# GNN on one core: the lower weight products of the matrix build go to GpSimd, VectorE reads its number rows from PSUM

## Chip, cores and metric

One core of a Trainium2 chip runs the whole program. The metric is the device time of one execution in microseconds. The engines are named as in the profile: PE is TensorE's matrix product, PEld its weight load, DVE is VectorE, ACT is ScalarE, POOL is GpSimd, SP is SyncE.

## The reference

A graph network with 3125 nodes of 128 features and 103125 directed edges, sorted by destination. Four layers follow each other, each with a residual and a layer norm. Two kinds of sum over edges stand in them: a plain sum (every edge counts 1) and a weighted sum.

```python
agg = segment_sum(x[src], dst, num_segments=x.shape[0])               # layers 0, 1 (twice), 3
neigh = zeros_like(h).at[dst].add(norm[:, None] * h[src])             # layer 2, four steps
norm = dinv[src] * dinv[dst] * edge_weight
x = _layernorm(x + _L0_gnn_ref(x, edge_index, ...), axis=-1)          # and so for each layer
```

The kernel makes dense matrices of both sums once ("the build") and multiplies by them afterwards: counts (edges from node a to node b, in fp16) and weights (the sum of those edges' weights, in fp32).

## The kernel before

Everything runs in one program with an instruction stream written by hand for each engine, ordered by semaphores.

**Records.** Up to about 57 us the edges of each destination are gathered into 64 slots (63 edges and the node itself), and four numbers of each slot are kept in fp16: two digits of the source node (`hi`, 0 to 124, and `lo`, 0 to 25), and the weight in two parts, `w1` (upper) and `w2` (lower, the rest of the fp32 weight). PE turns them (`record_rows`, L1404), and ACT writes them to the arrays `hi_c`, `lo_c` and `w_c` (`record_columns`); `col_ok` counts its 16 banks. The last four of these banks lie in PSUM bank 6.

**Build.** The destinations are worked in 13 pairs of blocks (`PAIRS`), a pair having 126 tiles (`T`) of 128 slots. For each tile a large one-hot of `hi` (128 wide) and a small one of `lo` (26 wide, `LO`) are made. A small one-hot has three planes in `hot_lo`: the plain one, and its products with `w1` and `w2`. PE multiplies the large by the small ones into PSUM (L1723): one product for counts and upper part together, and one that adds the lower part.

- VectorE, `produce(q, u)`: a pair is made in three steps of 42 tiles (`STEP_AT` = 0, 42, 84, 126), each with three instructions: the plain small one-hot (L816, 1092 elements), the large one-hot (L818, 5376), both products at once (L822, 2184). L816 and L818 compare a row of numbers (`iota_lo`, `iota_hi`, in SBUF) with the codes. Each step has one buffer, so L816 waits for PE (`sums_ok`) to have finished the step's last unit of the pair before. `hots_ok` counts finished steps.
- PE, `chunk(q, odd)`: a pair is 15 units, units 0 to 7 of 8 tiles (the last of 7), units 8 to 14 of 9, with four matmuls a tile. A unit uses two PSUM banks, and three units have room (banks 0 to 5), so a unit waits for `weights_out` of three units earlier. At `T` = 0, 42, 63 and 84 PE also waits for `hots_ok`. Ahead of units 3, 5, 9, 11 and 13 stand ten matmuls (a "lump", L1696) that apply the counts of the pair before to the input. PE's loop body is units 8 to 14 of a pair, then units 0 to 7 of the next.
- ACT, `leave`: a unit leaves PSUM by two instructions, counts (L1274) and weights (L1275), into `stg_c` and `stg_w`; after unit 13 also the lump's sum (L1280). SP stores these from there to DRAM.
- GpSimd: one memset of `stg_c[0][:, 0]` (L598), for which PE waits before its first unit (`blank_ok`), and then nothing until `sums_ok` says that the build is over.

The first pair has no units 0 to 7: VectorE begins with tiles 63 to 83, then tiles 84 to 125, then pair 1.

**After the build** (from about 250 us) PE multiplies by the matrices, streamed from DRAM (L1594 counts, L1601 weights). The diff touches nothing there.

Of the kernel before, what the change touches and what calls it, by code (L numbers as in the profile page):

```python
# [23 lines left out]
F16 = mybir.dt.float16  # L24
# [3 lines left out]
ALU = mybir.AluOpType  # L28
# [74 lines left out]
def build_program(nc, x, edge_pairs, edge_w, dst_blocks, edge_feats, w, out):  # L103

    ctx = ExitStack()
    with ctx:
# [3 lines left out]
        def sem(name):  # L110
            return ctx.enter_context(nc.semaphore(name))
# [171 lines left out]

        def record_bank(b, n):

            return ps[:, b % 4, 0:n * TPC] if b < 12 else ps[:, 6, (b - 12) * TPC:(b - 12 + n) * TPC]

        def first_bank(q, general):

            return 6 + q if q < 2 and not general else 2 + q % 2  # L290

        consts = sem("consts")
        x_in = sem("x_in")
# [31 lines left out]
        dinv_out = sem("dinv_out")  # L325
        dinv_in = sem("dinv_in")
        rows_in = sem("rows_in")
        wm_ok = sem("wm_ok")
        w1_ok = sem("w1_ok")
        squares_ok = sem("squares_ok")  # L330
# [199 lines left out]
        def _(pool):  # L530
# [63 lines left out]

            def fast():

                pool.wait_ge(rec_ok, RECS)
                nc.gpsimd.memset(stg_c[0][:, 0], 0.0).then_inc(blank_ok, 1)  # L598
                pool.wait_ge(sums_ok, UNITS * PAIRS + SUMS_PAD)
                feats_v = edge_feats.rearrange("(a b) t -> a (b t)", b=SLOTS)  # L600

                def gather(c):
                    nc.gpsimd.indirect_dma_start(attrs[c % 3].rearrange("p s t -> p (s t)"), None, feats_v,  # L603
                                                 bass.IndirectOffsetOnAxis(ptr8[:, c:c + 1], 1)).then_inc(attrs_in[c % 3], 16)

                def own_of(r, g):

                    i, n = item_no[(r, g, 0)], chunks_of(g)
                    slot = ring_c[(i + RING // 2) % RING][0:NP]
                    pool.wait_ge(slot_in[i % RING], 16 * (i // RING + 1))  # L610
                    return slot.rearrange("p c k n -> p (c k) n")[:, GROUP_AT[g]:GROUP_AT[g] + (n - 1) * (NC + 1) + 1:NC + 1, :]

                def ones(n):
                    return ident16[0:NP, 0:NP].unsqueeze(1).to_broadcast([NP, n, NP])

                def make_own(j, r, g):

                    n = chunks_of(g)
                    more = own_block[j % 2][:, 0:n, :]
                    nc.gpsimd.tensor_tensor(more, ones(n), own_more[:, GROUP_AT[g]:GROUP_AT[g] + n].unsqueeze(2)  # L620
                                            .to_broadcast([NP, n, NP]), ALU.mult).then_inc(own_ok, 1)

                def add_own(j, r, g):

                    block = own_of(r, g)
                    pool.wait_ge(own_ok, j + 1)
                    nc.gpsimd.tensor_tensor(block, block, own_block[j % 2][:, 0:chunks_of(g), :], ALU.add).then_inc(own_in, 1)  # L627

                def split_rows(g):

                    cs = slice(GROUP_AT[g], GROUP_AT[g + 1])
                    pool.wait_ge(v_ready, g + 1)
                    nc.gpsimd.tensor_copy(parts(1)[:, 0, cs, :], Xn[:, cs, :]).then_inc(high_ok, 1)
                    pool.wait_ge(high_ok, g + 1)
                    nc.gpsimd.tensor_tensor(parts(1)[:, 1, cs, :], Xn[:, cs, :], parts(1)[:, 0, cs, :],
                                            ALU.subtract).then_inc(parts_ready, 1)

                for c in range(3):
                    gather(c)
                pool.wait_ge(deg_ok, 1)  # L640
                make_own(0, 1, 0)
                for g in range(4):
                    split_rows(g)
                add_own(0, 1, 0)
                make_own(1, 1, 1)
                split_rows(4)
                split_rows(5)
                add_own(1, 1, 1)
                split_rows(6)
                for j, (r, g) in enumerate((r, g) for r in (1, 2) for g in range(GROUPS)):  # L650
                    if j >= 2:
                        make_own(j, r, g)
                        add_own(j, r, g)
                for c in range(3, NC):
                    pool.wait_ge(attrs_ok, c - 2)
                    gather(c)
                for g in range(GROUPS):
                    block = own_of(7, g)
                    nc.gpsimd.tensor_tensor(block, block, ones(chunks_of(g)), ALU.subtract).then_inc(own_in, 1)
# [5 lines left out]
        def _(dve):  # L665
# [136 lines left out]
            def produce(q, u, first=0):  # L802

                def code(cols, wide):
                    n = cols.shape[2]
                    return cols.rearrange("p q t j -> p (q t) j").unsqueeze(2).to_broadcast([128, n, wide // 2, 2])

                def numbers(row, n, wide):
                    return row.rearrange("p (a j) -> p a j", j=2).unsqueeze(1).to_broadcast([128, n, wide // 2, 2])

                t0, n = max(first, STEP_AT[u]), STEP_AT[u + 1] - max(first, STEP_AT[u])
                e = slice(t0 - STEP_AT[u], t0 - STEP_AT[u] + n)
                eq = hot_lo[u][:, 0, e, :]
                if not first:
                    dve.wait_ge(sums_ok, UNITS * q + UNITS_TO[u] - UNITS + SUMS_PAD)
                v.tensor_tensor(eq.rearrange("p t (a j) -> p t a j", j=2), numbers(iota_lo, n, LO),  # L816
                                code(lo_c[:, bass.ds(q, 1), t0:t0 + n, :], LO), ALU.is_equal).then_inc(eq_ok, 1)
                v.tensor_tensor(hot_hi[u][:, e, :].rearrange("p t (a j) -> p t a j", j=2), numbers(iota_hi, n, 128),  # L818
                                code(hi_c[:, bass.ds(q, 1), t0:t0 + n, :], 128), ALU.is_equal)
                dve.wait_ge(eq_ok, STEPS * q + u + 1)  # L820
                both = w_c[:, bass.ds(q, 1), t0:t0 + n, :, :].rearrange("p q t k j -> p (q t k) j")
                v.tensor_tensor(hot_lo[u][:, 1:3, e, :].rearrange("p k t m -> p t k m"),  # L822
                                eq.unsqueeze(2).to_broadcast([128, n, 2, LO]),
                                both.unsqueeze(2).to_broadcast([128, 2 * n, LO // 2, 2]), ALU.mult).then_inc(hots_ok, 1)


            lns = [0]
# [222 lines left out]

            def fast():
                dve.wait_ge(iotas, 1)
                dve.wait_ge(col_ok, 4)
                dve.sem_inc(eq_ok, 1)
                dve.sem_inc(hots_ok, 1)
# [316 lines left out]
        def _(pe):  # L1372
# [307 lines left out]
            def fast():  # L1680
# [21 lines left out]
                def chunk(q, odd):  # L1702
                    counts = (stg_all[0:NP, bass.ds((q + 1) % 2, 1), 0:STG_C // 2].bitcast(F16)
                              .rearrange("p a (j k t) -> p (a j) k t", j=2, k=NC))
                    for u in range(UNITS_OF[0], UNITS) if odd else range(0, UNITS_OF[0]):
                        if u == LUMP_AT[0]:
                            pe.wait_ge(counts_out, UNITS * q)
                        if u in LUMP_AT:
                            k0 = KCH * LUMP_AT.index(u)
                            sum_counts(q - 1, counts, range(k0, k0 + KCH))  # L1710
                        if u == NO_UNITS + 1:
                            pe.wait_ge(col_ok, 12)
                        pe.wait_ge(weights_out, UNITS * q + u - SLOTS3 + 1 + OUT_PAD)
                        bank = 2 * (u % SLOTS3)
                        for T in range(UNIT_AT[u], UNIT_AT[u + 1]):
                            step = sum(T >= a for a in STEP_AT) - 1
                            if T == STEP_AT[step] or T == TPC:
                                pe.wait_ge(hots_ok, STEPS * q + step + 1)
                            o, e = 2 * LO * (T - UNIT_AT[u]), T - STEP_AT[step]
                            for a, z in ((0, 2), (2, 3)):  # L1720
                                for j in range(2):
                                    rows = slice(SLOTS * j, SLOTS * j + SLOTS)
                                    ins = t.matmul(ps[:, bank + j, o + (LO if a else 0):o + 2 * LO], hot_hi[step][rows, e, :],  # L1723
                                                   hot_lo[step][rows, a:z, e, :],
                                                   start=(T == UNIT_AT[u] and not a), stop=False, skip_group_check=True)
                        ins.then_inc(sums_ok, 1)
# [129 lines left out]
```

## Time and profile before

| | us |
|---|---|
| median of three runs | 1073.33 (1070.99 to 1074.55) |
| profiled execution, its own time | 1075.03 |
| its span, first to last instruction | 1073.2 |
| PE busy | 1000.5 (93%) |
| DVE busy | 510.1 (48%) |
| ACT busy | 283.4 (26%) |
| POOL busy | 100.1 (9%) |

The mean granted clock of TensorE was 0.992 of full speed. The busy shares are of the whole span; the build is the stretch from about 57 to 250 us, and the change lies in it. A matmul counts as busy while it is in a pipeline, so PE at 93% is not PE at its peak.

### The profile page before, as it was taken

The page shows a single profiled execution, that of the slowest core. Times are in us where ns is not written, and L with a number is a line of the kernel's source. Part 1 is how long each engine was busy: PE and PEld are TensorE (multiplying, and loading weights), DVE is VectorE, ACT ScalarE, POOL GpSimd, SP SyncE. Part 2 cuts the span into 40 slices and gives each one's busy share as a digit, 9 for nine tenths or more (in the row PEclk, how much of TensorE's full clock was granted, in tenths as well). Part 3 has the DMA queues.
Part 4 walks back from the last instruction along what each step waited for, and adds up shares of the span by engine and source line. Part 5 has one row for each costly group of instructions (what it writes and reads, how often), then busy time and mean ns, then how long its engine had stood idle before and what let it go on. Part 6 is the DMA issues. An engine that isn't in the chain of part 4 may idle for free.

```text
span 1073.2 us, 24684 instructions
## 1 busy us (share of the span) xinstructions
PE 1000.5 (93%) x10246; PEld 595.3 (55%) x10246; DVE 510.1 (48%) x1033; ACT 283.4 (26%) x575; POOL 100.1 (9%) x122
## 2 busy tenths in 40 slices
PE   0379999999999999999999999999999999999997
PEld 0367777777546556444465444564445644447454
DVE  7889999993322244211242332242233434345344
ACT  0879999996200011100000000000000001112100
POOL 4610000003321200000000000000000000000100
PEclk9989999999999999999999999999999999999999
DMA  8326887889898847887669786598765897745951
GB/s 259 78 93 279 346 328 320 336 328 358 262 379 340 316 184 286 335 329 264 232 244 419 283 313 246 194 406 335 304 236 209 354 384 268 310 152 206 418 214 34
DMA packets 55970, 299.99 MB, mean 280 GB/s; under 512 B 7456, under 2 KB 10546, under 8 KB 52339
## 3 DMA queue, kind: packets, MB, share of 16 engines
q1 hardware_dynamic: 52576, 289.65, 70.1%
q0 software_dynamic: 3344, 9.67, 2.8%
q8 instruction: 32, 0.52, 0.2%
q14 instruction: 18, 0.15, 0.0%
HBM read 236.45 MB, written 62.86 MB: 279 GB/s over the span
## 4 chain that ended last, share of the span: by engine, by line
PE 88%; issue 3%; ACT 3%; POOL 2%; DVE 2%; DMA 1%; ACTq 0%; SPq 0%; DVEq 0%; POOLq 0%
PE ps L1601 49%; PE ps L1594 19%; PE ps L1696 7%; PE ps L1723 6%; PE ps L1513 2%; PE ps L1557 2%; PE ps L1544 2%; POOL arena L563 2%; ACT arena L1275 1%; ACT arena L1274 1%; DMA edge_table<-arena 1%; PE ps L1452 0%; DMA arena<-in_edge_w 0%; DMA arena<-edge_table,ptr 0%; PE ps L1739 0%
## 5 line engine op out<-in xcount | busy, mean ns | idle before, releaser
L1601 PE MATMUL ps<-arena 125*128 125x500 f32 (+2 forms) x700 | 267.8, 537 | 0.0
L1601 PE MATMUL ps<-arena,parts_even 125*128 125x500 f32 (+2 forms) x700 | 267.5, 537 | 0.0
L1601 PEld LDWEIGHTS ps<-arena,parts_even 125*128 125x128 f32 x700 | 130.5, 188 | 125.8 <-issue 111.3
L1601 PEld LDWEIGHTS ps<-arena 125*128 125x128 f32 x700 | 130.3, 188 | 124.8 <-issue 110.4
L978 DVE TENSOR_TENSOR arena<-ps,arena 128x500 f32<-128x500 f32 (+2 forms) x28 | 17.4, 623 | 296.8 <-PE ps L1601 296.8
L1359 ACT ACTIVATE arena<-arena,bcol 128x500 f32<-128x500 f32 (+2 forms) x28 | 18.7, 667 | 482.4 <-DVE arena L981 482.4
L1594 PE MATMUL ps<-arena 125*128 125x500 f16 (+3 forms) x700 | 137.3, 352 | 1.0 <-POOL arena L627 0.8
L1274 ACT ACTIVATE arena<-ps 128x450 f16<-128x450 f32 (+1 forms) x187 | 116.7, 624 | 13.2 <-PE ps L1723 13.2
L1723 PE MATMUL ps<-arena 64*128 64x52 f16 (+1 forms) x6300 | 98.1, 177 | 17.9 <-ACT arena L1275 14.3
L818 DVE TENSOR_TENSOR arena<-arena 128x5376 f16<-128x5376 f16 (+1 forms) x38 | 110.8, 2917 | 0.0
L1275 ACT ACTIVATE arena<-ps 128x450 f32<-128x450 f32 (+1 forms) x187 | 110.2, 589 | 0.0
L1723 PEld LDWEIGHTS ps<-arena 64*128 64x128 f16 x6300 | 87.6, 93 | 35.6 <-ACT arena L1275 17.4
L1594 PEld LDWEIGHTS ps<-arena 125*128 125x128 f16 (+1 forms) x700 | 66.8, 96 | 66.6 <-issue 1.5
L603 POOL DMA_INDIRECT arena<-in_edge_feats,ptr x25 | 23.6, 945 | 664.2 <-DVE S L1032 472.8
L1696 PE MATMUL ps<-arena,parts_even 125*128 x630 | 80.1, 273 | 2.9 <-issue 2.9
L1594 PE MATMUL ps<-arena,parts_even 125*128 125x500 f16 (+3 forms) x350 | 69.3, 352 | 0.0
L1696 PEld LDWEIGHTS ps<-arena,parts_even 125*128 125x128 f16 x630 | 56.1, 97 | 11.3 <-issue 3.2
L901 DVE SCALAR_TENSOR_TENSOR arena<-ps,inv_n,brow 125x128 f32<-125x128 f32 x50 | 14.2, 345 | 78.6 <-PE ps L1513 78.6
L1594 PEld LDWEIGHTS ps<-arena,parts_even 125*128 125x128 f16 (+1 forms) x350 | 33.5, 96 | 31.7 <-issue 0.5
L822 DVE TENSOR_TENSOR arena<-arena 128x2184 f16<-128x2184 f16 (+1 forms) x38 | 48.5, 1276 | 0.0
L1351 ACT ACTIVATE arena<-ps 128x500 f32<-128x500 f32 (+2 forms) x21 | 11.4, 542 | 104.7 <-PE ps L1594 104.7
L1364 ACT ACTIVATE std<-mv,eps_col 125x4 f32<-125x4 f32 (+2 forms) x21 | 6.2, 297 | 119.8 <-DVE mv L834 119.8
(189 smaller groups left out, 724.7 us busy)
## 6 DMA issues: line engine op xcount, KB each, us to landing
arena<-weight_mats SPq DMA_DIRECT2D x20, 3250.0 KB, 11.7
arena<-weight_mats SPq DMA_DIRECT2D x20, 3000.0 KB, 10.1
arena<-count_mats SPq DMA_DIRECT2D x15, 3125.0 KB, 17.7
weight_mats<-arena SPq DMA_DIRECT2D x25, 1562.5 KB, 8.0
count_mats<-arena SPq DMA_DIRECT2D x25, 781.2 KB, 3.7
arena<-weight_mats SPq DMA_DIRECT2D x4, 2437.5 KB, 8.7
arena<-weight_mats SPq DMA_DIRECT2D x4, 2250.0 KB, 8.0
arena<-count_mats SPq DMA_DIRECT2D x3, 2343.8 KB, 14.0
```

What stands on the lines that cost most here:

```text
L563: nc.gpsimd.indirect_dma_start(sdw[:, c].rearrange("p s t -> p (s t)"), None, table_v, bass.IndirectOffsetOnAxis(ptr3[:, c:c + 1], 1)).the ...
L603: nc.gpsimd.indirect_dma_start(attrs[c % 3].rearrange("p s t -> p (s t)"), None, feats_v, bass.IndirectOffsetOnAxis(ptr8[:, c:c + 1], 1)). ...
L818: v.tensor_tensor(hot_hi[u][:, e, :].rearrange("p t (a j) -> p t a j", j=2), numbers(iota_hi, n, 128), code(hi_c[:, bass.ds(q, 1), t0:t0 + ...
L822: v.tensor_tensor(hot_lo[u][:, 1:3, e, :].rearrange("p k t m -> p t k m"), eq.unsqueeze(2).to_broadcast([128, n, 2, LO]), both.unsqueeze(2 ...
L1274: s.activation(halves(stg_c), sums_of(u, 0), ACT.Copy).then_inc(counts_out, 1)
L1275: s.activation(halves(stg_w), sums_of(u, 1), ACT.Copy).then_inc(weights_out, 1)
L1513: ins = t.matmul(o, a, b[:, :], start=(i == 0 and not (general and r == 7)), stop=(i == len(terms) - 1), skip_group_check=(general and r = ...
L1544: t.matmul(ps[:, 4 + q % 2, 0:z - a], WT["L2_W"][:, :], XT[:, a:z], start=True, stop=True).then_inc(s2_done, 1)
L1594: ins = t.matmul(o, lhs, rhs, start=(not loop and k == 0 and j == 0), stop=(not loop and k == NC - 1 and j == 1))
L1601: ins = t.matmul(o, xs[:, k, :], rhs, start=(k == 0), stop=(k == NC - 1))
L1696: ins = t.matmul(o, parts_even[:, j, k, :], counts[:, :, k, :], start=(k == 0 and j == 0), stop=(k == NC - 1 and j == 1), skip_group_check ...
L1723: ins = t.matmul(ps[:, bank + j, o + (LO if a else 0):o + 2 * LO], hot_hi[step][rows, e, :], hot_lo[step][rows, a:z, e, :], start=(T == UN ...
```

## The change

The product of the plain small one-hot with the lower weight part `w2` moves from VectorE to GpSimd: one instruction for each step (`second_weights`), 38 in all, with a new semaphore `lowest_ok` that PE waits for beside `hots_ok`. VectorE's third instruction halves to the product with `w1`. The two number rows are copied once to PSUM bank 6 (`hi_numbers`, `lo_numbers`), and VectorE's two comparisons read them there; for this VectorE waits until the input's transposes have left banks 6 and 7 (`xt0_ok`), and the last four banks of `record_rows` move to bank 7. GpSimd does the first step's product before its memset. PE's wait for `col_ok` goes from 12 to 16 and ahead of the lump.

```diff
+        hi_numbers = ps[:, 6, 384:448].bitcast(F16)
+        lo_numbers = ps[:, 6, 448:448 + LO // 2].bitcast(F16)
...
             def fast():
 
+                def second_weights(q, u, first=0):
+
+                    t0, n = max(first, STEP_AT[u]), STEP_AT[u + 1] - max(first, STEP_AT[u])
+                    e = slice(t0 - STEP_AT[u], t0 - STEP_AT[u] + n)
+                    pool.wait_ge(eq_ok, STEPS * q + u + 1)
+                    nc.gpsimd.tensor_tensor(hot_lo[u][:, 2, e, :], hot_lo[u][:, 0, e, :],
+                                            w_c[:, q, t0:t0 + n, 1, 0].unsqueeze(2).to_broadcast([128, n, LO]),
+                                            ALU.mult).then_inc(lowest_ok, 1)
+
+                pool.sem_inc(lowest_ok, 1)
+                second_weights(0, 1, TPC)
                 pool.wait_ge(rec_ok, RECS)
                 nc.gpsimd.memset(stg_c[0][:, 0], 0.0).then_inc(blank_ok, 1)
+                second_weights(0, 2)
+                pool.wait_ge(col_ok, 16)
+                for q in range(1, PAIRS):
+                    for u in range(STEPS):
+                        second_weights(q, u)
...
-                v.tensor_tensor(eq.rearrange("p t (a j) -> p t a j", j=2), numbers(iota_lo, n, LO),
+                v.tensor_tensor(eq.rearrange("p t (a j) -> p t a j", j=2), numbers(lo_numbers, n, LO),
                                 code(lo_c[:, bass.ds(q, 1), t0:t0 + n, :], LO), ALU.is_equal).then_inc(eq_ok, 1)
-                v.tensor_tensor(hot_hi[u][:, e, :].rearrange("p t (a j) -> p t a j", j=2), numbers(iota_hi, n, 128),
+                v.tensor_tensor(hot_hi[u][:, e, :].rearrange("p t (a j) -> p t a j", j=2), numbers(hi_numbers, n, 128),
                                 code(hi_c[:, bass.ds(q, 1), t0:t0 + n, :], 128), ALU.is_equal)
                 dve.wait_ge(eq_ok, STEPS * q + u + 1)
-                both = w_c[:, bass.ds(q, 1), t0:t0 + n, :, :].rearrange("p q t k j -> p (q t k) j")
-                v.tensor_tensor(hot_lo[u][:, 1:3, e, :].rearrange("p k t m -> p t k m"),
-                                eq.unsqueeze(2).to_broadcast([128, n, 2, LO]),
-                                both.unsqueeze(2).to_broadcast([128, 2 * n, LO // 2, 2]), ALU.mult).then_inc(hots_ok, 1)
+                v.tensor_tensor(hot_lo[u][:, 1, e, :].rearrange("p t (a j) -> p t a j", j=2),
+                                eq.rearrange("p t (a j) -> p t a j", j=2),
+                                code(w_c[:, bass.ds(q, 1), t0:t0 + n, 0, :], LO), ALU.mult).then_inc(hots_ok, 1)
...
                 dve.wait_ge(iotas, 1)
+                dve.wait_ge(xt0_ok, GROUPS)
+                v.tensor_copy(ps[:, 6, 384:448], at(116200, 128, [64]))
+                link(v.tensor_copy(ps[:, 6, 448:448 + LO // 2], at(116456, 128, [LO // 2])))
                 dve.wait_ge(col_ok, 4)
...
+                        if u == NO_UNITS + 1:
+                            pe.wait_ge(col_ok, 16)
                         if u in LUMP_AT:
...
-                        if u == NO_UNITS + 1:
-                            pe.wait_ge(col_ok, 12)
...
                             if T == STEP_AT[step] or T == TPC:
                                 pe.wait_ge(hots_ok, STEPS * q + step + 1)
+                                pe.wait_ge(lowest_ok, STEPS * q + step + 1)
```

## Rows read from the trace of the kernel before

**Rows 1.** Window of two pairs: busy us (instructions) of each engine, clock, DMA, GB/s.
```profile
138.20:167.30 29.10, 26.66 (x1110) 22.69 (x1109) 28.44 (x19) 27.98 (x64) 0.00 (x0) 1.00 0.81 330
```

**Rows 2.** Chain that ended last, 138 to 168 us: shares; start, us, what.
```profile
by line: PE ps L1696 41.9%; PE ps L1723 35.1%; issue 9.2%; ACT arena L1275 7.0%; ACT arena L1274 4.8%; ACTq L1273 0.7%; ACT x_buf L1280 0.5%; ACTq L1280 0.4%; ACTq L1297 0.3%; ACTq L1287 0.1%; ACTq L1288 0.1%
...
149.38 0.05 issue
149.43 0.56 PE ps L1723 x32
...
154.25 0.53 ACT arena L1275
154.78 0.13 issue
154.91 0.62 PE ps L1723 x36
```

**Rows 3.** Timeline of VectorE in the same pair: start, us, instruction, idle before.
```profile
152.30 1.29 DVE L822 TENSOR_TENSOR arena<-arena 128x2184 f16<-128x2184 f16 x1
153.93 0.73 DVE L816 TENSOR_TENSOR arena<-arena 128x1092 f16<-128x1092 f16 x1 [0.33 <-PE ps L1723]
...
157.44 1.29 DVE L822 TENSOR_TENSOR arena<-arena 128x2184 f16<-128x2184 f16 x1
```

**Rows 4.** Timeline of PE's weight loads, same pair.
```profile
156.64 0.97 PEld L1723 LDWEIGHTS ps<-arena 64*128 64x128 f16 x72 [0.21 <-ACT arena L1275]
...
158.82 0.97 PEld L1723 LDWEIGHTS ps<-arena 64*128 64x128 f16 x72 [0.21 <-issue]
```

**Rows 5.** Groups of VectorE by form: shape, count, busy us, mean ns, idle.
```profile
L924 DVE SCALAR_TENSOR_TENSOR arena<-arena,x_buf 125x512 f32<-125x512 f32 x5 | 3.5, 692 | 0.2
L1008 DVE TENSOR_TENSOR arena<-ps,brow 125x512 f32<-125x512 f32 x5 | 3.5, 692 | 16.6 <-PE ps L1513 16.6
```

**Rows 6.** Groups of GpSimd by form.
```profile
L620 POOL TENSOR_TENSOR arena<-ident,own_more 125x500 f16<-125x500 f16 x10 | 10.4, 1043 | 0.0
L620 POOL TENSOR_TENSOR arena<-ident,own_more 125x250 f16<-125x250 f16 x2 | 1.2, 604 | 0.0
```

**Rows 7.** Timeline of VectorE and GpSimd, 301 to 315 us.
```profile
301.65 1.13 DVE L901 SCALAR_TENSOR_TENSOR arena<-ps,inv_n,brow 125x128 f32<-125x128 f32 x4 [8.67 <-PE ps L1513]
302.35 1.07 POOL L627 TENSOR_TENSOR arena<-arena 125x500 f16<-125x500 f16 x1 [5.60 <-DMA arena<-count_mats]
303.37 1.20 POOL L620 TENSOR_TENSOR arena<-ident,own_more 125x500 f16<-125x500 f16 x1
303.73 1.12 DVE L854 CAST parts_even<-arena 125x512 f16<-125x512 f32 x1
...
313.18 1.12 DVE L901 SCALAR_TENSOR_TENSOR arena<-ps,inv_n,brow 125x128 f32<-125x128 f32 x4 [7.60 <-PE ps L1513]
...
314.81 0.43 DVE L854 CAST parts_even<-arena 125x512 f16<-125x512 f32 x1
```

**Rows 8.** Timeline of the build's start, 56 to 65 us.
```profile
56.17 2.70 POOL L598 MEMSET arena<- 128x3125 f16 x1 [7.62 <-DVE mode L798]
...
57.04 0.44 DVE L816 TENSOR_TENSOR arena<-arena 128x546 f16<-128x546 f16 x1 [1.08 <-issue]
...
60.23 0.62 PE L1723 MATMUL ps<-arena 64*128 64x52 f16 x36 [1.35 <-DVE arena L822]
...
64.36 0.46 PE L1723 MATMUL ps<-arena 64*128 64x52 f16 x24 [1.63 <-DVE arena L822]
```

**Rows 9.** Chain that ended last, 75 to 86 us.
```profile
75.70 2.89 issue
...
81.61 2.20 PE ps L1696 x10
...
84.95 1.18 PE ps L1696 x10
```

**Rows 10.** Window behind that stall: the columns of group 1.
```profile
78.00:79.00 1.00, 0.40 (x5) 0.19 (x7) 0.45 (x1) 0.00 (x0) 0.00 (x0) 0.50 0.06 25
```

More of the change, by code:

```diff
@@ L284, in record_bank @@
         def record_bank(b, n):
-            return ps[:, b % 4, 0:n * TPC] if b < 12 else ps[:, 6, (b - 12) * TPC:(b - 12 + n) * TPC]
+            return ps[:, b % 4, 0:n * TPC] if b < 12 else ps[:, SUM_BANK, (b - 12) * TPC:(b - 12 + n) * TPC]
         def first_bank(q, general):
             return 6 + q if q < 2 and not general else 2 + q % 2
+        hi_numbers = ps[:, 6, 384:448].bitcast(F16)
+        lo_numbers = ps[:, 6, 448:448 + LO // 2].bitcast(F16)
         consts = sem("consts")
@@ L327, in build_program @@
         rows_in = sem("rows_in")
+        lowest_ok = sem("lowest_ok")
         wm_ok = sem("wm_ok")
```

## The prediction

> **What bounds the kernel now.** I read the windows of the build first, then the chain that ended last in one pair, then VectorE's and PE's timelines of that pair, and last the build's start. The windows show three engines close to full: in 29.10 us, which hold 1110 matmuls and so two pairs (2 x (504 + 50) = 1108), VectorE is busy 28.44 us, ScalarE 27.98 and PE 26.66 [rows 1]. A pair thus takes 14.55 us. VectorE is the fullest and the one that the change relieves, so busy shares promise a gain. The chain says otherwise: between 138 and 168 us it runs over PE's matmuls (77%) and ScalarE's two copies (12%), with not one piece on VectorE [rows 2]. PE fills a unit's banks, ScalarE empties them, and PE waits for that: the copy that begins at 154.25 us releases PE at 154.91, the start of unit 8, and another copy releases unit 2 at 149.43 [rows 2].
>
> The reader should check that VectorE is really ahead. Its step that ends at 153.59 us (152.30 + 1.29) is step 2 of the pair; PE comes to tile 84 in the run that starts at 156.64, after 48 of 72 loads, at 156.64 + 48 x 0.0135 = 157.29 us. That is 3.7 us after the step was ready [rows 3, 4]. The next step (step 0 of the pair after) ends at 158.73, when PE has not yet begun the run of 158.82, units 11 and 12 of the old pair, and units 13 and 14 follow before it is needed [rows 3, 4]. And VectorE itself stands 0.33 us a pair waiting for PE to free a buffer [rows 3]. It is full because it has just as much work as the loop lasts, not because the loop waits for it.
>
> **The change, part by part.**
>
> *VectorE's third instruction.* 2184 elements took 1.29 us and 1092 took 0.73 (L816) [rows 3], so 0.56 / 1092 = 0.51 ns an element and about 0.17 us fixed. Halving it saves 0.56 us a step, 1.7 us a pair. Since PE finds its one-hots 3.7 us early, this buys nothing in the loop: VectorE's wait for PE grows from 0.33 to about 2 us. Cover: it would cost time again only if VectorE's three steps came to over 14.55 us.
>
> *The comparisons with a row in PSUM.* No row shows an fp16 two-input operation that reads PSUM. Lower bound: unchanged, 0.73 and about 2.9 us (from the end of L816, 154.66, to the start of L822, 157.44) [rows 3]. Upper bound: one element at a time, as in fp32, where 512 elements take 692 ns, or 0.17 + 512 x 1.02 [rows 5]. The two comparisons have 6468 elements, so 6468 x 0.51 = 3.3 us a step more. In fp32 the row with an operand in PSUM (L1008) and the one with both in SBUF (L924) take the same 692 ns [rows 5]; PSUM alone cost nothing there, and I take the lower bound. The Trainium skill, "VectorE: DVE Perf Modes", section "The perf-mode tier table", speaks against the change: it gives a two-tensor operation half the rate once any operand is in PSUM, while "Vector Engine (DVE) Microarchitecture Reference", section 5.1, ties the doubled rate to 2-byte operands with unit steps, whatever the memory. By the first the sum would be that of rival A, by the second the one made here; no row of this trace decides between them.
>
> *GpSimd's multiply.* 500 fp16 elements with a broadcast operand took 1043 ns and 250 took 604 [rows 6]: 1.76 ns an element and 0.165 us fixed. 1092 elements: 2.08 us, three times a pair 6.3 us of 14.55. It starts when L816 ends and runs beside the large comparison, which lasts about 2.8 us more; so it is done 0.7 us before VectorE's last product, and PE's second wait is met earlier than its first.
>
> *Do the two engines block each other?* Where GpSimd's 1.20 us operation ran (303.37 to 304.57), VectorE's cast out of SBUF took 1.12 us instead of 0.43; where GpSimd's operation of 302.35 ran, VectorE's four L901, with an operand in PSUM, took 1.13 against 1.12 undisturbed [rows 7]. The changed comparisons are of the second kind. Bounds: nothing, or GpSimd's whole 2.08 us a step. I take nothing, as both rows point there.
>
> *PE's second wait.* Four more a pair, at tiles 0, 42, 63, 84. A wait that is already met costs nothing seen: 72 loads with a `hots_ok` wait in their middle (units 9 and 10) and 72 without (11 and 12) both take 0.97 us [rows 4]. A wait behind one that has just been released is paid: PE starts 0.05 us after ScalarE's release at unit 2, with one wait, and 0.13 at unit 8, with two [rows 2]. So the third wait at unit 8 adds about 0.08 us (bounds 0 and 0.13), on the chain, in 12 pairs: 1.0 us (0 to 1.6).
>
> *The start.* VectorE adds a wait, met by then, and two small copies: some 0.4 us by the 0.44 of L816's small form [rows 8]. GpSimd's memset started at 56.17 and released PE long before its start at 60.23. Now a multiply stands ahead of it: the plain one-hot is done at 57.04 + 0.4 + 0.44 = 57.9; 546 elements take 0.165 + 546 x 1.76 ns = 1.13 us, to 59.1; the memset's 2.70 brings 61.8. PE starts between that and 1.35 us later (60.23 less 58.87, the old memset's end, rounded); I take 0.4: 62.2. It had 60.23 to 64.36 for the tiles up to 83, of which 1.63 was waiting: 2.5 us of work. So it comes to tile 84 at 64.7, 0.3 later than before (0 to 1.3) [rows 8]. By then VectorE's step 2 (0.4 later, 0.28 and 0.56 shorter) and GpSimd's second multiply (61.8 + 2.1 = 63.9) are ready: behind VectorE's lateness came PE's, and now only PE's counts.
>
> *The clock.* PE idles from about 58.9 to 62.2, some 3.3 us. A stall of 2.89 us, at 75.70, left it at half the clock (0.50, 1.2 GHz) [rows 9, 10], where ten matmuls of a lump took 2.20 us, and 1.18 again afterwards [rows 9]. I expect the longer idle time to do the same here, and take one lump at half clock: 1.0 us (0, if the clock holds; 2.5 with two lumps, 2.0, and about 0.5 for the small matmuls).
>
> *Nothing else.* The `col_ok` wait is met (62.2 is after ScalarE's last record copy, which precedes its first unit). Bank 7 for bank 6 in the records changes no order. GpSimd's queue was empty until the build's end, and no DMA of its own stands behind the new waits.
>
> *Sum.* 1.0 + 0.3 + 1.0 = 2.3 us: the profiled execution's span goes from 1073.2 to 1075.5, its own time (1.8 more than the span) from 1075.03 to 1077.3, and the median of 1073.33, which I use, to 1075.6.
>
> **The rivals.**
>
> *A: PSUM halves VectorE's rate.* A step takes 4.8 us now (one L822's start to the next, 5.14, less the wait of 0.33 [rows 3]); it grows by 3.3 and shrinks by 0.56 to 7.5, a pair takes 22.6 us, VectorE binds, and 12 pairs give 12 x (22.6 - 14.55) = 97 us: 1170. It decides from 4.85 us a step, where VectorE fills the pair. For it: no fp16 row with PSUM. Against: rows 5. Chance 0.08.
>
> *B: GpSimd blocks VectorE, or is much slower than L620.* If the comparison and the multiply exclude each other, a step is 4.8 - 0.56 + 2.08 = 6.3, a pair 19.0, and 12 x 4.4 = 53 us more: 1126. It decides when the blocked time exceeds 0.6 us a step (4.85 less 4.24). For it: the cast in rows 7. Against: L901 there. Chance 0.06.
>
> *C: VectorE did bind, and the loop shortens (faster).* Then the next bound is ScalarE's 27.98 of 29.10 [rows 1]: 0.56 us a pair, 12 pairs, -6.7 us and 1066.6, or with the terms of the start 1068. Its place would be a wait for `hots_ok` in the loop; it decides if PE meets any unfinished step. For it: VectorE's 98%. Against: the chain and 3.7 us of lead. Chance 0.05.
>
> *D: the first-pass stall moves.* The 2.89 us at 75.70, between two matmuls with no semaphore, looks like PE's program being fetched the first time; new instructions shift what is fetched when. Gone, it and the half clock after it (1.0 for the lump) give back 3.9: 1071.7. Chance 0.06.
>
> **How the numbers follow.** The forecast, PE's chain with small terms, has 0.75. Its own range: nothing added and the stall partly gone, down to 1071; 1.6 + 1.3 + 2.5 = 5.4 above, 1078.7, and the spread of the median (1.2) makes 1080. A and B (0.14) lie above; of C and D (0.11) the lower end takes in most at 1069. So 1069 to 1080. A measurement of this kernel can tell about 0.3%, 3.2 us, from no change. Of the forecast a quarter (0.19) comes out above +3.2, the clock's and the start's upper bounds together; slower is 0.19 + 0.14 = 0.33, faster C and a part of D, 0.08, and same the rest, 0.59.
>
> **What the changed profile would show.** Right: the two comparisons keep 0.73 and about 2.9 us; VectorE's third instruction 0.73; VectorE idle about 2 us a pair, released by PE; GpSimd's instructions about 2.1 us each; a pair of 14.6 us, the chain still on PE and ScalarE, and 0.2 us of issue at unit 8 instead of 0.13; PE's first L1723 near 62.2, and a window at clock 0.50 behind it. Wrong: PE released in the loop by L822's successor or by GpSimd, a pair away from 14.6 us by over 0.2, or PE starting at 60.2 as before.

## The result and the profile after

The changed kernel takes 1078.18 us (median of six runs, 1076.74 to 1079.46) against 1073.33: ratio 1.0049 [1.0033, 1.0065]. It is slower, by 4.85 us between the medians and by 5.3 (3.5 to 7.0) as the ratio has it. Ratios here and below stand with their 95% interval; they leave out one execution of 4567 us, of the kernel before without its wait at unit 8, over four times as long as any other. The profiled execution has an own time of 1078.18, a span of 1076.1 and a mean clock of 0.989. Its lines: L836 and L838 are VectorE's comparisons, L841 its product with `w1`, L606 GpSimd's multiply, L613 the memset, L1746 the build's matmuls, L1718 the lump, L1296 and L1297 ScalarE's copies, L1302 the lump's sum.

The same window of 29.10 us as in [rows 1], with the same columns:

```profile
138.20:167.30 29.10, 26.56 (x1109) 22.62 (x1107) 24.98 (x19) 27.75 (x63) 12.19 (x6) 1.00 0.80 326
```

VectorE has lost 3.5 us of work and GpSimd has gained 12.2, yet PE and ScalarE did no more in the same time. The chain of that stretch (shares; start, us, what) answers to [rows 2]:

```profile
by line: PE ps L1718 41.6%; PE ps L1746 35.0%; issue 9.2%; ACT arena L1297 6.9%; ACT arena L1296 4.8%; ACT x_buf L1302 1.2%; ACTq L1295 0.7%; ACTq L1302 0.4%; ACTq L1319 0.3%; ACTq L1309 0.1%; ACTq L1310 0.1%
...
141.64 0.52 ACT arena L1297
142.16 0.23 issue
142.39 0.62 PE ps L1746 x27
...
156.27 0.53 ACT arena L1297
156.80 0.23 issue
157.03 0.62 PE ps L1746 x27
```

PE and ScalarE still set the pair, VectorE still has no piece. ScalarE releases unit 8 at 142.16 and at 156.80, 14.64 us apart, where [rows 1] gave 14.55; the issue time there is 0.23 us where [rows 2] had 0.13. VectorE's timeline of that pair, and GpSimd's (start, us, instruction, idle before):

```profile
149.71 0.73 DVE L836 TENSOR_TENSOR arena<-ps,arena 128x1092 f16<-128x1092 f16 x1
150.35 2.95 DVE L838 TENSOR_TENSOR arena<-ps,arena 128x5376 f16<-128x5376 f16 x1
153.22 0.72 DVE L841 TENSOR_TENSOR arena<-arena 128x1092 f16<-128x1092 f16 x1
155.95 0.73 DVE L836 TENSOR_TENSOR arena<-ps,arena 128x1092 f16<-128x1092 f16 x1 [2.02 <-PE ps L1746]
```

```profile
150.51 2.03 POOL L606 TENSOR_TENSOR arena<-arena 128x1092 f16<-128x1092 f16 x1 [2.23 <-DVE arena L836]
```

Against [rows 3]: the third instruction takes 0.72 us instead of 1.29, and the wait for PE 2.02 instead of 0.33. GpSimd is done at 152.54, 0.68 us before L841 starts. Over the whole kernel (groups by form: count, busy us, mean ns, idle):

```profile
L838 DVE TENSOR_TENSOR arena<-ps,arena 128x5376 f16<-128x5376 f16 x37 | 109.1, 2948 | 0.0
L841 DVE TENSOR_TENSOR arena<-arena 128x1092 f16<-128x1092 f16 x37 | 27.0, 731 | 0.0
L836 DVE TENSOR_TENSOR arena<-ps,arena 128x1092 f16<-128x1092 f16 x37 | 26.8, 724 | 27.5 <-PE ps L1746 26.9
```

With a row in PSUM the comparisons take 724 and 2948 ns. With the row in SBUF, in the kernel before, the same view gives 725 and 2954:

```profile
L818 DVE TENSOR_TENSOR arena<-arena 128x5376 f16<-128x5376 f16 x37 | 109.3, 2954 | 0.0
L816 DVE TENSOR_TENSOR arena<-arena 128x1092 f16<-128x1092 f16 x37 | 26.8, 725 | 5.9 <-PE ps L1723 5.9
```

The start, which answers to [rows 8], in the timelines of GpSimd, VectorE and PE:

```profile
57.15 1.11 POOL L606 TENSOR_TENSOR arena<-arena 128x546 f16<-128x546 f16 x1 [9.07 <-DVE arena L836]
...
58.20 2.70 POOL L613 MEMSET arena<- 128x3125 f16 x1
...
60.86 2.02 POOL L606 TENSOR_TENSOR arena<-arena 128x1092 f16<-128x1092 f16 x1
...
61.46 0.69 PE L1746 MATMUL ps<-arena 64*128 64x52 f16 x36 [2.47 <-POOL arena L613]
...
62.08 2.26 PE L1718 MATMUL ps<-arena,parts_even 125*128 x10
...
62.29 1.18 DVE L841 TENSOR_TENSOR arena<-arena 128x1092 f16<-128x1092 f16 x1
```

PE now waits for the memset, which stands behind the first multiply, and its first lump takes 2.26 us. Two windows of 2 us (columns as in [rows 1]; the clock is the third number from the end) and pieces of the chain behind them, which answer to [rows 9]:

```profile
62.00:64.00 2.00, 2.00 (x19) 1.36 (x13) 2.00 (x3) 1.05 (x2) 0.89 (x1) 0.50 0.00 0
72.00:74.00 2.00, 1.93 (x46) 1.59 (x46) 2.00 (x2) 1.99 (x5) 1.54 (x1) 0.51 0.82 331
```

```profile
71.14 0.94 issue
72.07 0.88 PE ps L1746 x34
72.95 2.20 PE ps L1718 x10
...
77.11 2.76 issue
...
83.30 2.20 PE ps L1718 x10
...
88.75 1.18 PE ps L1718 x10
```

Three lumps ran at half clock (0.50, 1.2 GHz) where [rows 9] have one: behind the wait for the memset, behind an issue piece of 0.94 us, and behind the first-pass stall, 2.76 us here and 2.89 in [rows 9]. The second is not the change's alone: a second profile of the kernel before has an issue piece of 0.83 us at 70.27 and then a lump of 2.20.

**Where the time went.** The record phase ends up to 1.5 us earlier or later from one execution to another, so I count from the end of an instruction that all kernels have just ahead of the build, VectorE's last one on `degr`. "First matmul" is the build's, "store" is SP's first issue of a store of counts, "lump" is the lump of pair 1 ahead of unit 13 (at 88.75 above), "loop" runs from there to PE's first matmul after the build's loop.

| profiled execution | own time | first matmul | store | store to lump | loop |
|---|---|---|---|---|---|
| before | 1075.03 | 4.27 | 14.84 | 16.34 | 163.19 |
| before, second profile | 1076.46 | 4.70 | 14.84 | 16.88 | 163.2 |
| before, third profile | 1074.75 | 5.20 | 14.85 | 16.02 | 163.2 |
| after | 1078.18 | 6.39 | 16.51 | 17.17 | 164.36 |
| after, second profile | 1075.67 | 6.39 | 16.48 | 14.39 | 164.37 |

Two terms repeat in every profile: the loop is 1.2 us longer and the first store comes 1.65 us later, 2.85 in all. What lies between the store and the lump holds the stall, and it differs by 2.8 us between two executions of the same changed kernel.

The traces point to what PE waits for in the stall. The page lists a DMA queue of instructions, q8, with 32 packets of about 16 KB. In all 14 profiles of this document PE goes on 1.4 to 1.7 us after one of these packets has ended: in the kernel before the packet ends at 77.02 us and PE goes on at 78.59, in the two profiles of the changed kernel at 78.22 and 79.87, and at 75.47 and 77.19. The packet begins 1.5 us before the shortest stall (0.91) and 1.5 us into the longest (3.95). So the stall is most likely a piece of PE's program that comes late, as rival D supposed; no experiment moved the packet by itself, and what brings it earlier or later stays open. The shorter piece of 0.94 us ends the same way, 1.4 us after a packet.

### The profile page after: what moved, and what is told of

The parts are those of the page before. It is cut to its first block, busy times and chain, and to the rows that moved or that the text cites. A ratio compares the mean times of both kernels' runs of the same rounds, so it can differ in the third digit from the quotient of the medians.

```text
span 1076.1 us, 24777 instructions
## 1 busy us (share of the span) xinstructions
PE 1006.3 (94%) x10246; PEld 599.5 (56%) x10246; DVE 490.1 (46%) x1035; ACT 283.6 (26%) x575; POOL 175.9 (16%) x160
## 4 chain that ended last, share of the span: by engine, by line
PE 89%; ACT 3%; issue 3%; DVE 2%; POOL 2%; DMA 1%; ACTq 0%; SPq 0%; DVEq 0%; POOLq 0%
PE ps L1623 49%; PE ps L1616 19%; PE ps L1718 7%; PE ps L1746 6%; PE ps L1535 2%; PE ps L1579 2%; PE ps L1566 2%; ACT arena L1297 1%; POOL arena L567 1%; ACT arena L1296 1%; DMA edge_table<-arena 0%; DMA arena<-in_edge_w 0%; PE ps L1474 0%; DMA arena<-edge_table,ptr 0%; PE ps L1762 0%
## 5 line engine op out<-in xcount | busy, mean ns | idle before, releaser
L1296 ACT ACTIVATE arena<-ps 128x450 f16<-128x450 f32 (+1 forms) x187 | 115.9, 620 | 16.6 <-PE ps L1746 15.6
L1746 PE MATMUL ps<-arena 64*128 64x52 f16 (+1 forms) x6300 | 98.9, 177 | 17.9 <-ACT arena L1297 12.8
L838 DVE TENSOR_TENSOR arena<-ps,arena 128x5376 f16<-128x5376 f16 (+1 forms) x38 | 110.6, 2911 | 0.0
L1297 ACT ACTIVATE arena<-ps 128x450 f32<-128x450 f32 (+1 forms) x187 | 109.2, 584 | 0.0
L1746 PEld LDWEIGHTS ps<-arena 64*128 64x128 f16 x6300 | 88.6, 93 | 35.8 <-issue 21.4
L606 POOL TENSOR_TENSOR arena<-arena 128x1092 f16<-128x1092 f16 (+1 forms) x38 | 76.3, 2008 | 113.5 <-DVE arena L836 113.5
L1718 PE MATMUL ps<-arena,parts_even 125*128 x630 | 82.2, 277 | 2.8 <-issue 2.8
L1718 PEld LDWEIGHTS ps<-arena,parts_even 125*128 125x128 f16 x630 | 56.9, 99 | 11.9 <-issue 3.0
L836 DVE TENSOR_TENSOR arena<-ps,arena 128x1092 f16<-128x1092 f16 (+1 forms) x38 | 27.2, 717 | 27.7 <-PE ps L1746 26.9
L1426 PE MATMUL ps<-ident,arena 125*128 125x63 f16 x200 | 10.4, 233 | 31.2 <-DVEq L768 31.1
```

The source lines that it names most:

```text
L606: nc.gpsimd.tensor_tensor(hot_lo[u][:, 2, e, :], hot_lo[u][:, 0, e, :], w_c[:, q, t0:t0 + n, 1, 0].unsqueeze(2).to_broadcast([128, n, LO]) ...
L1296: s.activation(halves(stg_c), sums_of(u, 0), ACT.Copy).then_inc(counts_out, 1)
L1297: s.activation(halves(stg_w), sums_of(u, 1), ACT.Copy).then_inc(weights_out, 1)
L1718: ins = t.matmul(o, parts_even[:, j, k, :], counts[:, :, k, :], start=(k == 0 and j == 0), stop=(k == NC - 1 and j == 1), skip_group_check ...
```

## The experiments

Each ratio is to runs of the kernel before that stood beside the experiment; their medians are 1073.8 to 1074.4 us.

**One wait, nothing else.** The kernel before, with a second, already met wait beside each `hots_ok`:

```diff
                                 pe.wait_ge(hots_ok, STEPS * q + step + 1)
+                                pe.wait_ge(eq_ok, STEPS * q + step + 1)
```

> The kernel before, with a second wait (eq_ok, met earlier) beside each hots_ok wait of PE's loop: the waits of the change alone, nothing for GpSimd. My theory: issue ahead of unit 8 is 0.23 us, a pair takes 14.65, and the loop 1.2 us more; the start of the build up to the first store keeps its 14.8 us after the degrees. If the stall of the first pass (the next matmul comes 7.8 us after the first store before the change, 8.2 to 8.8 after it) hangs on where PE's instructions lie, it is 8.2 to 8.8 here too, and the median 1.6 to 2.1 us over the kernel before; if it hangs on GpSimd's or VectorE's work, it stays at 7.8, and the median is 1.2 us over.

Measured: 1075.93 us, ratio 1.0020 [1.0002, 1.0037]. The chain at unit 8:

```profile
154.45 0.23 issue
```

The loop takes 164.42 us, as in the changed kernel (164.36), with no work moved. The store is at 14.84, as before. So the wait alone makes the loop's 1.2 us, and none of the start. The expectation's other reading stays undecided: here the next matmul comes 7.2 us after the store, which is neither 7.8 nor 8.2 to 8.8, and the stall differs between executions of one kernel anyway.

**The same wait taken out of unit 8.** In the changed kernel PE waits once ahead of the loop and, in it, for `lowest_ok` only at tiles 0, 42 and 84:

```diff
                                 pe.wait_ge(hots_ok, STEPS * q + step + 1)
-                                pe.wait_ge(lowest_ok, STEPS * q + step + 1)
+                                if T == STEP_AT[step]:
+                                    pe.wait_ge(lowest_ok, STEPS * q + step + 1)
...
                 pe.wait_ge(blank_ok, 1)
+                pe.wait_ge(lowest_ok, 2)
```

> The changed kernel, without the lowest_ok wait at tile 63 in PE's loop (it stands once ahead of the loop; tile 42's wait covers it afterwards). My theory: the third wait of unit 8 costs 0.1 us a pair on the chain. Then the issue time ahead of unit 8 falls from 0.23 to 0.13 us, the pair from 14.65 to 14.55, and the median by 1.2 us to about 1077.0. Rival, the pair is longer for GpSimd's load on the memory: the pair stays at 14.65 and the median at 1078.2.

Measured: 1077.25 us, 1.0039 [1.0025, 1.0054]. Unit 8's issue time is back at

```profile
157.05 0.13 issue
```

and the loop at 163.20. The store stays late (16.31). The loop's part comes out as it went in; the rest of the loss does not lie in the loop.

**The kernel before without its own `hots_ok` wait at unit 8** (`if T == STEP_AT[step]:` instead of `if T == STEP_AT[step] or T == TPC:`, and one wait ahead of the loop):

> The kernel before with the hots_ok wait at tile 63 of each pair taken out of the loop (met long before; one wait ahead of the loop instead). Theory: each met wait at unit 8 that stands behind a released one costs about 0.1 us, so the issue piece at unit 8 falls from 0.13 to 0.05 us, a pair takes about 14.47 us, the loop 162.3 instead of 163.2 us, and the time falls by about 0.9 us: ratio 0.999 (0.998 to 1.000). Rival (only a third wait costs, the second is free): issue stays at 0.13 and the loop at 163.2 us.

Measured: 1073.26 us, 0.9984 [0.9966, 1.0002]; the loop takes 162.30 us, 0.9 less. The time can't be told from no change, the loop can: unit 8 with one, two and three waits has 0.05, 0.13 and 0.23 us of issue, and loops of 162.30, 163.19 and 164.4 us.

**The memset ahead of the first multiply**, in the changed kernel:

```diff
-                second_weights(0, 1, TPC)
                 pool.wait_ge(rec_ok, RECS)
                 nc.gpsimd.memset(stg_c[0][:, 0], 0.0).then_inc(blank_ok, 1)
+                second_weights(0, 1, TPC)
```

> The changed kernel, with GpSimd's memset put ahead of its first multiply again. My theory: of the 4.85 us lost, about 2.5 us are the start, where PE stands idle for the memset behind the multiply and then works at half clock. Then PE's first build product comes about 4.3 us after VectorE's last degree instruction (as before the change) and not 6.4, no window between 60 and 70 us shows a clock near 0.50, and the median is about 1075.7 us (+2.4 on before). Rival, GpSimd's 38 multiplies slow the other engines all through the build: the start matters little and the median stays at about 1078.

Measured: 1077.1 us, 1.0040 [1.0024, 1.0056]. Pieces of PE's timeline, then of its chain:

```profile
59.58 0.62 PE L1746 MATMUL ps<-arena 64*128 64x52 f16 x36 [1.46 <-DVE arena L841]
61.15 1.24 PE L1718 MATMUL ps<-arena,parts_even 125*128 x10 [0.95 <-ACT arena L1225]
```

```profile
74.70 3.95 issue
```

PE starts at 4.68 instead of 6.39, its lump takes 1.24 us, at the full clock, and the store is back at 15.00. So the order of GpSimd's two instructions made the start's 1.5 us in this profile. But it also has a stall of 3.95 us behind the store, and the time fell by much less than I expected: the start does not account for what the loop leaves over.

**VectorE's relief alone.** The kernel before with the `w1` product only; the product with `w2` is left out, and PE's second matmul reads the `w1` plane, so the weights lack their lower part:

```diff
-                v.tensor_tensor(hot_lo[u][:, 1:3, e, :].rearrange("p k t m -> p t k m"),
...
+                v.tensor_tensor(hot_lo[u][:, 1, e, :].rearrange("p t (a j) -> p t a j", j=2),
...
-for a, z in ((0, 2), (2, 3)):
+for a, z in ((0, 2), (1, 2)):
```

> The kernel before, with VectorE's third instruction halved and nothing put in its place: the product with the lower weight part is left out, and PE multiplies by the upper one twice. This is VectorE's relief alone. My theory: VectorE was 3.7 us ahead of PE, so the pair stays at 14.55 us, VectorE's wait for PE grows from 0.33 to about 2 us a pair, and the median stays within 1 us of 1073.3 (up to 0.6 less from the start, where PE waits for VectorE at tile 84). Rival, VectorE bound the loop: the pair falls to about 14.0 and the median to 1066.6.

Measured: 1074.56 us, 1.0002 [0.9986, 1.0018]. VectorE's timeline, one pair:

```profile
152.37 0.73 DVE L816 TENSOR_TENSOR arena<-arena 128x1092 f16<-128x1092 f16 x1 [2.02 <-PE ps L1722]
...
166.93 0.73 DVE L816 TENSOR_TENSOR arena<-arena 128x1092 f16<-128x1092 f16 x1 [2.02 <-PE ps L1722]
```

The pair takes 14.56 us as before and VectorE waits 2.02 us of it. Taken without any price, the relief buys nothing. Rival C falls.

**The number rows back in SBUF** (`iota_lo` and `iota_hi` in the changed kernel's comparisons, GpSimd's multiply as it is):

```diff
-numbers(lo_numbers, n, LO)
+numbers(iota_lo, n, LO)
...
-numbers(hi_numbers, n, 128)
+numbers(iota_hi, n, 128)
```

> The changed kernel, with the number rows read from SBUF as before (the copies to PSUM stay). My theory: a VectorE operation with both inputs in SBUF and GpSimd's multiply exclude each other, so each step of 4.14 us grows by GpSimd's 2.03 to about 6.2, a pair takes 18.5 us, bound by VectorE, and the median is about 1078 + 12 x 3.9 = 1125 us. Rival, they run side by side whatever the memory and the rows in PSUM were not needed: the pair stays at 14.65 and the median at 1078.

Measured: 1114.26 us, 1.0385 [1.0345, 1.0426]. VectorE's timeline of a step, and GpSimd's:

```profile
144.27 2.95 DVE L838 TENSOR_TENSOR arena<-arena 128x5376 f16<-128x5376 f16 x1
147.14 2.55 DVE L841 TENSOR_TENSOR arena<-arena 128x1092 f16<-128x1092 f16 x1
149.61 0.71 DVE L836 TENSOR_TENSOR arena<-arena 128x1092 f16<-128x1092 f16 x1
150.25 2.94 DVE L838 TENSOR_TENSOR arena<-arena 128x5376 f16<-128x5376 f16 x1
```

```profile
144.43 4.68 POOL L606 TENSOR_TENSOR arena<-arena 128x1092 f16<-128x1092 f16 x1 [1.30 <-DVE arena L836]
```

GpSimd's multiply begins beside a VectorE comparison that started earlier and keeps its full speed; the multiply ends at 149.11, 1.9 us (about its own length) after that comparison. VectorE's next product then stands behind the multiply and takes 2.55 us. A step takes 5.98 us, a pair 17.9, and the chain now runs over VectorE. That is a little less than expected (6.2 and 18.5, 1125 us). This is the mechanism of rival B, and the PSUM rows are what keeps it out. The Trainium skill, "SBUF — State Buffer", section "SBUF: two separate sides", has it as an exclusive lock between a GpSimd instruction that reads SBUF and a VectorE instruction with two SBUF inputs, held for the whole instruction by whichever starts first; the trace agrees, with 4.68 us for 2.03 and 2.55 for 0.72.

**The changed kernel again**, for a second time and profile:

> The changed kernel again, beside the runs of this call. My theory and its rival both expect what was measured: 1.004 to 1.005 of the kernel before.

Measured: 1078.04 us, 1.0050 [1.0031, 1.0070]. Its chain:

```profile
75.98 1.21 issue
...
80.14 2.20 PE ps L1718 x10
```

The stall is 1.21 us here and 2.76 in the first profile, and no lump before it ran at half clock but the start's (1.94 us); that is the 2.8 us between the two profiles in the table.

**All waits at unit 8 and the memset.** The changed kernel with the memset first and both waits of tile 63 ahead of the loop (the edits of the experiments above):

> The changed kernel with the memset first, and with both waits of tile 63 (hots_ok, lowest_ok) taken out of PE's loop and put once ahead of it. My theory: the issue time ahead of unit 8 falls from 0.23 to 0.05 us, a pair from 14.65 to 14.47, so the loop gains 2.2 us on the changed kernel and 1.0 on the one before; with the start of the run before (memset first) the median is about 3 us under the changed kernel, near the kernel before (1.000 to 1.001). Rival, ScalarE's emptying alone sets the pair, and PE's later start only fills slack: the pair stays at 14.55.

Measured: 1074.14 us, 1.0014 [0.9997, 1.0031]. The chain at unit 8 has

```profile
153.80 0.05 issue
```

and the loop takes 162.30 us. With a loop that is 0.9 us shorter than before's there is no gain: by the ratio 1.5 + 0.9 = 2.4 us (0.6 to 4.2) are still lost elsewhere, of which this profile shows 1.0 ahead of the first store (15.80 for 14.84). Its first lump ran at half clock although the memset stood first, so the order of GpSimd's instructions does not settle the start alone:

```profile
61.24 1.86 PE ps L1718 x10
```

**Using the freed VectorE time.** On top of that, the copy of the lump's sum moves from ScalarE to VectorE, where the pair has 2 us to spare:

```diff
-                        if u == LUMP_AT[-1] and not first:
-                            sum_out(q - 1)
...
                 with dve.Fori(2, PAIRS) as q:
                     produce(q, 0)
                     produce(q, 1)
+                    sum_out(q - 2)
                     produce(q, 2)
```

> The kernel of the run above, with the copy of the lump's sum (256 ns of ScalarE's time once a pair, behind unit 13 on the chain) moved to VectorE, which now waits 2 us a pair. My theory: the loop is set by PE and ScalarE, and VectorE's freed time is worth something only where it takes work from these. The pair falls by 0.25 us to about 14.2, twelve pairs give 3 us more, and the median is about 0.997 of the kernel before. Rival, a VectorE instruction put between its steps delays the one-hots as much as it relieves ScalarE: the pair stays at 14.47 or grows.

Measured: 1069.72 us, 0.9962 [0.9944, 0.9980]. VectorE's timeline:

```profile
152.19 0.73 DVE L836 TENSOR_TENSOR arena<-ps,arena 128x1092 f16<-128x1092 f16 x1 [1.37 <-PE ps L1756]
...
160.47 0.41 DVE L1085 TENSOR_SCALAR x_buf<-ps 128x250 f32 x1
...
166.38 0.73 DVE L836 TENSOR_TENSOR arena<-ps,arena 128x1092 f16<-128x1092 f16 x1 [1.37 <-PE ps L1756]
```

A pair takes 14.19 us and VectorE still waits 1.37 of it. This version beats both kernels, by relieving ScalarE, which is on the chain.

**The same without the change.** The kernel before, with the wait of tile 63 ahead of the loop and the sum's copy on VectorE:

> The kernel before (lower product on VectorE, GpSimd does nothing in the loop), with the hots_ok wait at tile 63 ahead of the loop and the copy of the lump's sum moved from ScalarE to VectorE, as in e7. Theory: the gain of e7 needs the VectorE time that the change frees. VectorE's own work of a pair is 14.55 less 0.33 of waiting = 14.22 us, the copy adds 0.41, so VectorE fills 14.6 us and becomes the bound: a pair of about 14.6 us, ratio 0.999 to 1.001, VectorE's wait for PE gone. Rival (the sum copy on ScalarE was all that mattered, the product moved to GpSimd is not needed): a pair of 14.2 us as in e7, ratio about 0.996.

Measured: 1072.92 us, 1.0003 [0.9987, 1.0018]. VectorE's timeline, then the chain of the first pass:

```profile
159.02 1.29 DVE L822 TENSOR_TENSOR arena<-arena 128x2184 f16<-128x2184 f16 x1
160.23 0.41 DVE L1063 TENSOR_SCALAR x_buf<-ps 128x250 f32 x1
160.56 0.72 DVE L816 TENSOR_TENSOR arena<-arena 128x1092 f16<-128x1092 f16 x1
```

```profile
73.75 1.07 PE ps L1706 x9
74.82 0.91 issue
...
82.55 1.18 PE ps L1706 x10
```

VectorE works without a gap, a pair takes 14.46 us (the copies begin at 145.77 and 160.23; 14.6 was expected), and the gain is gone. So the multiply on GpSimd is worth something, once VectorE is given work that ScalarE had.

**The kernel before twice more**, to catch an execution of its lower group (below):

> The kernel before, unchanged, for one more profile. Its executions fall into two groups, about a third near 1070.4 us and the rest near 1074.7, while none of the changed kernel's 15 lies near the lower one. Theory: an execution of the lower group lacks PE's stall of 2 to 4 us in the first pass over the build's program, and the half clock behind it (1.0 us a lump); the profile of one would show PE's chain from the build's first matmul to the lump of pair 1 about 4 us shorter than the 26.9 us shown so far, and nothing else moved. Rival: the stall is there and the 4.3 us lie elsewhere, in the records before the build or after its end.

> The same kernel before once more, with the same two readings: in an execution near 1070.4 us the stretch from the build's first matmul to the lump of pair 1 is about 4 us under 26.9 us (theory), or as long as before (rival).

Measured: 1076.46 and 1074.75 us, so neither belongs to the lower group, and the two readings are not told apart by them. Their stalls are 2.58 and 3.17 us, with half clock behind.

**What the spread says.** The times of the kernel before fall into two groups with a gap between 1072.3 and 1073.3 us: of 84 runs that stood beside these experiments 29 lie below it (mean about 1070.5) and 55 above (about 1074.7), 4.2 us apart. Of the changed kernel's 15 runs the lowest is 1075.67 and the mean 1078.1. Against the upper group alone that is 3.4 us more, of which the two terms that repeat make 2.85. Had a third of them been 4.2 us faster, as before, their mean would be lower by 0.35 x 4.2 = 1.5 us; with the fixed 2.85 that makes 4.35 of the 4.9 us between the means of all these runs (1078.1 and 1073.25).

The lower group is probably a short first-pass stall with less half clock behind it. Two things speak for this. The record has a mean granted clock for each run: it is 0.9950 on average in the lower group and 0.9928 in the upper, so the lower runs spent less time at half clock. And the profile of the kernel before with the sum's copy on VectorE, whose start is that of before (store at 14.84), has a stall of 0.91 us, its next three lumps take 1.18, and it comes to the lump of pair 1 12.64 us after the store instead of 16.34. Half clock came to it one lump later:

```profile
87.63 2.26 PE ps L1706 x10
```

In that kernel VectorE has no gap in the loop, and its 12 runs show no two groups (1071.4 to 1074.1). But no execution of the lower group itself was profiled, and why the changed kernel has none stays open; a short stall alone does not make one, as its profile with 1.21 us still has half clock at the start and behind the stall, and 1075.67 us. The counts do not single out a part of it: with the memset first, and with the wait at unit 8 taken out, none of 12 runs stands apart below the others; with both and the other wait out, 3 of 12 lie somewhat lower (1071.0 to 1072.2); with the added wait alone, 2 of 12 (1070.8 and 1071.3).

## Why the prediction was right and wrong

The time, 1078.2, lies inside the range, 2.6 us above the forecast of 1075.6, and on the slow side of the 0.3% bound: what came was the case given 0.33, not the favoured 0.59. That the range held is partly luck: its upper end was added up from the upper bounds of three terms, and what went beyond the 0.3% was a fourth that the sum left out.

- *PE and ScalarE set the loop, VectorE's relief buys nothing:* right. The product without its lower half left the pair at 14.56 us and VectorE 2.02 us of waiting, as forecast. Rival C is excluded.
- *The comparisons keep their rate:* right, 724 and 2948 ns against 725 and 2954. Rival A is excluded. The Trainium skill, "Vector Engine (DVE) Microarchitecture Reference", section 5.1, ties the doubled rate to 2-byte operands with unit steps; the trace agrees. The Trainium skill, "VectorE: DVE Perf Modes", section "The perf-mode tier table", has half the rate with any operand in PSUM; the trace does not agree, and the measurement decides.
- *GpSimd's multiply takes 2.08 us and ends 0.7 us before VectorE's last product:* right, 2.03 and 0.68 us.
- *The engines do not block each other:* right in the loop. It rests on the operand in PSUM, as the SBUF experiment shows (+3.85%). The prediction looked at the two comparisons only; the product with `w1`, with both inputs in SBUF, is of the other kind, and at the start, where the memset had pushed a multiply back to 60.86, it took 1.18 us. In the loop the multiply is over before the product begins.
- *The wait at unit 8 costs 0.08 us a pair, 1.0 in all:* right, 0.10 and 1.2, shown from both sides: added alone, and taken out.
- *The start, 0.3, and the clock, 1.0:* the mechanism was right in the two profiles (memset behind the multiply, first matmul forecast 6.2 us after the mark and found at 6.39, half clock in the first lump), the sum a little small: 1.65 us at the first store against 1.3. The matmuls around the lump ran at half clock too, which the forecast kept only in its upper bound.
- *What failed is the sum's silence on the first-pass stall.* The sum took the stall and the one lump behind it as fixed parts of the profiled execution and let it move only in rival D, as a gain. It is no fixed part: 0.91 to 3.95 us in these profiles, and it ends behind a packet of the instruction queue. The kernel before has a third of its executions in a lower group and the changed kernel none, which is about 1.5 us of the mean by the count of runs. With the start's 0.35 and the wait's 0.2 that takes the sum from 2.3 to 4.35, over the bound of 3.2, where the two terms that repeat, 2.85, would have stayed under it. The remaining 0.5 us of the 4.9 between the means is within the interval of the ratio (3.5 to 7.0). That the stall makes the two groups is supported by one profile and by the granted clocks, not shown, and why the changed kernel has no lower group stays open.

## What to carry to other kernels

An engine with the highest busy share may be full because it has as much work as the loop lasts; look for it in the chain before relieving it, and if it isn't there, hand it work from an engine that is, as the copy of the sum did here. Where work goes to another engine, count the waits that this adds behind a released wait on the critical engine, and what stands behind the new instruction in the other engine's queue. One profile is one execution: where a kernel's own runs form two groups, ask which one the profile shows and whether the change moves runs between them.

## What the runs showed of the hardware

- A met wait behind one that has just been released costs PE about 0.1 us: 0.05, 0.13 and 0.23 us of issue with one, two and three waits.
- A fp16 comparison of VectorE with one input in PSUM runs at the rate that it has with both in SBUF, and next to a GpSimd multiply it keeps it (2.95 us beside a multiply of 2.03).
- With both inputs in SBUF the two engines' instructions take turns: 4.68 us for a multiply of 2.03, 2.55 for a product of 0.72.
- The first pass of PE over the build's loop stalls between two matmuls with no semaphore in sight, by 0.91 to 3.95 us, and by 1.21 and 2.76 in two executions of the same kernel. In all 14 profiles PE goes on 1.4 to 1.7 us after the end of a packet of the instruction queue q8 (about 16 KB).
